# The first twelve expert pieces in full f32, with W1 fetched piece by piece, and their list made two slots earlier

### What does this kernel compute?

```
# x: (4, 32, 49, 128): 6272 tokens of 128 channels, f32
x = x + spiking_attention(ln(x))        # LIF neurons over T = 4 on q, k, v, the attention's y and the projection
t = x.reshape(tokens, 128)
xt = ln(t)
gate = softmax(xt @ Wg)                 # 8 experts
topv, topi = top_k(gate, 2); topv /= sum(topv) + 1e-6
for e in range(8):
    h = gelu(xt @ W1[e] + b1[e])        # 128 -> 512, f32
    out += (h @ W2[e] + b2[e]) * scores[:, e]     # 512 -> 128
t = t + out
```

### Which lines change?

The pieces 0 to 11 are multiplied by W1 in one f32 product in place of three fp32r ones. Their W1 (256 KB) is fetched by DMA per piece into parts of the H buffers that the recurrence has done with; ScalarE copies their turned rows from PSUM, and VectorE neither splits rows nor W1 for them. The list of the first 23 pieces is made in slot 14, one operation per point of the recurrence, where it was a chain at the head of slot 16. ScalarE's queue fetches the rows of pieces 0 and 1 at the end of slot 15. Eleven steps stand in slots 16 to 19 in place of ten, from point 4 of slot 17 on, and the loads of the whole W1 begin after block 10 in place of 11.

```diff
     EARLY_GATES = 4
     EARLY = -(-(2 * 128 * GATE_CUTS[EARLY_GATES] - E * (ROWS - 1)) // ROWS)
     B1_SLOT = 4
-    W1_FROM = 11
-    PAD_AT = 14
+    W1_FROM = 10
+    FETCHED = 2
+    PAD_AT = 15
...
     LAST_CUT = 4
     assert R * 4 <= FINISHED[0] and R * 6 <= FINISHED[1] and LAST == 6
-    STEP_AT = {(16, 20): 0, (17, 9): 1, (17, 15): 2, (17, 21): 3, (18, 9): 4, (18, 15): 5, (18, 21): 6,
-               (19, 9): 7, (19, 15): 8, (19, 21): 9}
+    STEP_AT = {(16, 20): 0, (17, 4): 1, (17, 10): 2, (17, 16): 3, (17, 22): 4, (18, 6): 5, (18, 14): 6, (18, 22): 7,
+               (19, 8): 8, (19, 15): 9, (19, 21): 10}
+    PRODUCTS_IN = {16: [0, 1], 17: [2, 3, 4], 18: [5, 6, 7], 19: [8, 9, 10]}
+    WHOLE = max(STEP_AT.values()) + 2
+    LIST_SLOT, LIST_AT = 14, 6
+    EARLY_LISTED = 3
     ONE_BANK = 12
...
         w1_low = [sb(f"w1_low{i}", [128, HID], F32R) for i in range(2)]
         rows_high = [sb(f"rows_high{i}", [128, ROWS], F32R) for i in range(2)]
         rows_low = [sb(f"rows_low{i}", [128, ROWS], F32R) for i in range(2)]
+        done_with = [H[i][:, 0:3].rearrange("p w s n -> p (w s n)")
+                     for i in ((BLOCKS - 3) % 3, (BLOCKS - 2) % 3, (BLOCKS - 1) % 3)]
+        w1_whole = [done_with[i // 2][:, i % 2 * HID:i % 2 * HID + HID] for i in range(DEEP)]
+        rows_whole = [done_with[2][:, i * ROWS:i * ROWS + ROWS] for i in range(2)]
         pad_rows = sb("pad_rows", [128, HALVES, PAYLOAD])
         twice_token = sb("twice_token", [128, TILES])
         gate = sb("gate", [128, 5, GR, E])
...
                 sp.dma_start(rows_in[j % DEEP][:], by_expert[bass.ds(start, ROWS), :]
                              .rearrange("(p a) c -> p a c", a=HALVES)).then_inc(piece_in[j % DEEP], 16)
+            def fetch_w1(j):
+                e = sp.value_load(piece_expert[0:1, j:j + 1], min_val=0, max_val=E - 1)
+                if j >= DEEP:
+                    sp.wait_ge(up_done, HB * (AHEAD + j - DEEP + 1))
+                sp.dma_start(w1_whole[j % DEEP], W1[bass.ds(e, 1), :, :].rearrange("e c h -> c (e h)")
+                             ).then_inc(w1_piece_in[j % DEEP], 16)
...
                         sp.wait_ge(scattered[i], sent_until(last + SENDING))
             for i in range(BLOCKS - 1):
+                if i == LIST_SLOT:
+                    sp.wait_ge(pieces_ready, EARLY_LISTED)
+                    sp.wait_ge(block_done, LIST_SLOT)
+                    for j in range(FETCHED):
+                        fetch_w1(j)
                 reshape_y(i)
                 if 0 <= i - W1_FROM < 4:
                     load_w1(i - W1_FROM)
-            sp.wait_ge(pieces_ready, 1)
+            sp.wait_ge(block_done, LIST_SLOT + 1)
+            for j in range(FETCHED, DEEP):
+                fetch_w1(j)
             scattered_until(EARLY_GATES)
-            for j in range(DEEP):
+            for j in range(FETCHED, DEEP):
                 fetch(j)
             reshape_y(BLOCKS - 1)
             for j in range(DEEP, EARLY):
                 fetch(j)
+                if j < WHOLE:
+                    fetch_w1(j)
                 if j == PAD_AT:
...
+                if j in (0, EARLY):
+                    act.wait_ge(pieces_ready, EARLY_LISTED + 1 if j else EARLY_LISTED)
+                e = expert_of_gelu[j] = act.value_load(piece_expert[0:1, j:j + 1], min_val=0, max_val=E - 1)
+                return e
+            def fetch_first():
+                act.wait_ge(pieces_ready, EARLY_LISTED)
+                for i in range(min(SENDING, EARLY_GATES)):
+                    last = max(g for g in range(EARLY_GATES) if g % SENDING == i)
+                    act.wait_ge(scattered[i], sent_until(last + SENDING))
+                for j in range(FETCHED):
+                    start = act.value_load(piece_start[0:1, j:j + 1], min_val=0, max_val=E * CAP)
+                    act.dma_start(rows_in[j][:], by_expert[bass.ds(start, ROWS), :]
+                                  .rearrange("(p a) c -> p a c", a=HALVES)).then_inc(piece_in[j], 16)
+            def copy_rows(j):
+                expert_for_gelu(j)
+                act.wait_ge(piece_turned, j + 1)
+                act.wait_ge(up_done, HB * (j + 1))
+                nc.scalar.activation(rows_whole[j % 2], PS[:, turn_bank(j), 0:ROWS],
+                                     ACT.Copy).then_inc(piece_copied, 1)
...
             def piece_on_act(j):
                 if j == 0:
                     act.wait_ge(b1_copied, 1)
+                if 0 < j < WHOLE - 1:
+                    copy_rows(j + 1)
                 gelu(j)
-                if j + AHEAD < PIECES:
+                if WHOLE <= j + AHEAD < PIECES:
...
                     mask_kv(slot - 1)
                 for it in ring[slot][0][1:]:
                     copy_item(it)
-                late_steps = steps_in(slot) if slot > BLOCKS else []
-                for k in late_steps[:1]:
-                    piece_on_act(k)
+                products = PRODUCTS_IN.get(slot, [])
+                if slot > BLOCKS:
+                    for k in products[:1]:
+                        piece_on_act(k)
+                elif products:
+                    copy_rows(0)
                 if slot >= 0:
                     for x_ in norms(slot):
                         spread(*x_)
                 if 1 <= slot <= BLOCKS:
                     copy_y(slot - 1)
                 if slot == BLOCKS:
-                    for j in range(AHEAD):
-                        round_w1(j)
-                for k in late_steps[1:2]:
+                    copy_rows(1)
+                    piece_on_act(0)
+                for k in products[1:2] if slot > BLOCKS else []:
                     piece_on_act(k)
                 if slot >= 0:
                     for x_ in norms(slot):
                         normalise(*x_)
                 for it in ring[slot][1]:
...
                 e = expert_of[j] = v.value_load(piece_expert[0:1, j:j + 1], min_val=0, max_val=E - 1)
+                if j < WHOLE:
+                    return
+                if j == WHOLE:
+                    v.wait_ge(w1_in, 16 * 4)
                 w1 = w1_rows[:, bass.ds(e * HID, HID)]
-                if j >= AHEAD:
-                    rows_up(j, b)
-                v.wait_ge(w1_rounded, j + 1)
+                rows_up(j, b)
+                v.wait_ge(w1_rounded, j - WHOLE + 1)
                 v.tensor_tensor(w1_low[b % 2][:], w1, w1_high[b % 2][:].bitcast(F32), ALU.subtract)
-                if j >= AHEAD:
-                    rows_down(j, b)
+                rows_down(j, b)
...
             def next_piece(j):
                 set_up(j + AHEAD, (j + AHEAD) % DEEP)
+                if j + AHEAD < WHOLE:
+                    set_target(j + AHEAD, (j + AHEAD) % DEEP)
                 add_b2(j)
-                set_target(j + AHEAD, (j + AHEAD) % DEEP)
+                if j + AHEAD >= WHOLE:
+                    set_target(j + AHEAD, (j + AHEAD) % DEEP)
             def piece_step(k):
                 if k == 0:
-                    v.wait_ge(w1_in, 16 * 4)
+                    v.wait_ge(pieces_ready, EARLY_LISTED)
                     for j in range(AHEAD):
                         set_up(j, j)
-                    for j in range(AHEAD):
-                        rows_up(j, j)
-                        rows_down(j, j)
                         set_target(j, j)
                 else:
                     next_piece(k - 1)
...
+                after = lambda *names: steps.wait(max(list_mark[n] for n in names))
+                have, full, skip = (count1[:, k] for k in (0, 1, 3))
+                expert, start = piece_f[:, 0, 0:EARLY], piece_f[:, 1, 0:EARLY]
+                if stage == 0:
+                    v.wait_ge(filled_ready, EARLY_GATES)
+                    list_mark["have"] = do(v.scalar_tensor_tensor(have, filled[:], -float(ROWS - 1), region[:], ALU.add,
+                                                                  ALU.subtract))
+                elif stage == 1:
+                    after("have")
+                    list_mark["tally"] = do(v.tensor_tensor(
+                        early_tally[:], counts_at[:].unsqueeze(1).to_broadcast([128, E, COUNTS]),
+                        have.unsqueeze(2).to_broadcast([128, E, COUNTS]), ALU.is_lt))
+                elif stage == 2:
+                    after("tally")
+                    list_mark["full"] = do(v.tensor_reduce(full, early_tally[:], AX.X, ALU.add))
+                elif stage == 3:
+                    after("full")
+                    list_mark["sums"] = do(v.tensor_tensor(early_tally[:, :, 0:E], upto[:], spread_to(full, E), ALU.mult))
+                elif stage == 4:
...
+                    list_mark["start"] = do(v.scalar_tensor_tensor(start, piece_no[:, 0:EARLY], float(ROWS), start,
+                                                                   ALU.mult, ALU.add))
+                elif stage == 12:
+                    after("expert")
```

(100 more changed lines are left out.)

9 lines of the change are left out of this document (1 added, 8 removed).

### Where does the old version spend its time?

The page is one execution under the profiler, slowest core; times in us unless marked ns, Lnnn a source line. Parts: engine busy times, 40 slices in busy tenths (PEclk is TensorE's granted clock), DMA queues, the critical chain, the costliest instruction groups (busy, mean ns, idle before and its releaser), DMA issues.

```text
span 462.1 us, 10016 instructions
## 1 busy us (share of the span) xinstructions
PE 330.8 (72%) x2628; PEld 276.8 (60%) x2628; DVE 365.5 (79%) x1461; ACT 288.4 (62%) x685; POOL 233.2 (50%) x239
## 2 busy tenths in 40 slices
PE   2756766756467476433297888889999999999860
PEld 2433434434244243221196878889999899999860
DVE  5599999999999979999788787855565655699652
ACT  3476775667575675544386588556566566798641
POOL 5000000038388138684563777777777556566560
PEclk9978867667577757775579999999999999999995
DMA  5921111111122104443431234423333226554815
GB/s 152 292 89 29 18 19 18 19 32 53 43 59 53 28 20 105 109 94 106 94 86 53 83 81 140 134 78 98 88 88 91 73 76 221 176 180 113 261 45 160
DMA packets 62230, 43.39 MB, mean 94 GB/s; under 512 B 29137, under 2 KB 56825, under 8 KB 62176
## 3 DMA queue, kind: packets, MB, share of 16 engines
q1 hardware_dynamic: 53728, 28.85, 24.7%
q0 software_dynamic: 6720, 12.97, 9.1%
q10 hardware_dynamic: 1728, 0.94, 0.7%
HBM read 22.09 MB, written 19.91 MB: 91 GB/s over the span
## 4 chain that ended last, share of the span: by engine, by line
DVE 44%; PE 34%; issue 6%; DMA 6%; ACT 5%; DVEq 2%; SPq 1%; POOLq 0%; POOL 0%; ACTq 0%
PE PS L1564 14%; DVE U L1318 7%; DVE H_all L1296 7%; DVE VV L1308 7%; PE PS L1548 4%; PE PS L1549 4%; PE PS L1550 4%; DVE stats L832 4%; PE PS L1418 2%; DMA H_all<-by_token 2%; DMA rows_in<-by_expert 2%; DVE spikes L1330 2%; PE PS L1533 2%; ACT XN L638 2%; DVEq L1100 1%
## 5 line engine op out<-in xcount | busy, mean ns | idle before, releaser
L594 POOL DMA_INDIRECT by_expert<-XG,place x98 | 111.4, 1137 | 156.1 <-DVE place L993 128.1
L579 POOL DMA_INDIRECT by_token<-osp,target x112 | 115.5, 1031 | 60.6 <-issue 60.0
L716 ACT ACTIVATE hid<-PS,b1c 128x256 f32<-128x256 f32 x224 | 88.0, 475 | 53.5 <-PE PS L1550 52.4
L1564 PE MATMUL PS<-W_s,hid 128*128 x896 | 108.8, 275 | 0.0
L1564 PEld LDWEIGHTS PS<-W_s,hid 128*128 128x128 f32 x896 | 104.6, 192 | 0.0
L1548 PE MATMUL PS<-rows_high,w_high 128*128 128x256 f32 x224 | 69.0, 308 | 7.5 <-DVE rows_low L1118 5.7
L1549 PE MATMUL PS<-rows_low,w_high 128*128 128x256 f32 x224 | 63.9, 285 | 0.0
L1550 PE MATMUL PS<-rows_high,w_low 128*128 128x256 f32 x224 | 63.7, 284 | 0.0
L1418 PE MATMUL PS<-xT,wT 128*128 128x392 f32 x96 | 55.9, 707 | 0.7 <-ACT xT L649 0.7
L1134 DVE TENSOR_TENSOR osp<-PS,b2b 128x256 f32<-128x256 f32 x56 | 23.7, 423 | 39.5 <-PE PS L1564 38.9
L1308 DVE SCALAR_TENSOR_TENSOR VV<-H_all 128x98 f32<-128x98 f32 (+3 forms) x206 | 53.3, 281 | 1.0
(11 more groups left out here) (193 smaller groups left out, 521.2 us busy)
## 6 DMA issues: line engine op xcount, KB each, us to landing
rows_in<-by_expert SPq DMA_DIRECT2D x56, 130.0 KB, 2.3
H_all<-by_token SPq DMA_DIRECT2D x4, 896.0 KB, 7.2
X<-in_x SPq DMA_DIRECT2D x7, 448.0 KB, 6.2
out<-X SPq DMA_DIRECT2D x6, 448.0 KB, 4.5
xT<-in_L_ffn_W SPq DMA_DIRECT2D x4, 512.0 KB
by_token<-osp,target POOLq DMA_INDIRECT x112
xT<-by_token SPq DMA_DIRECT2D x2, 896.0 KB, 10.4
y_rows<-y_cols SPq DMA_DIRECT2D x16, 98.0 KB, 4.4
```

Of the source, the lines that this page charges most:

```text
L579: pool.indirect_dma_start(by_token, bass.IndirectOffsetOnAxis(ap=target[b][:, a:a + 1], axis=0), rows_out[b][:, a, :], None, bounds_check= ...
L594: pool.indirect_dma_start(by_expert, bass.IndirectOffsetOnAxis(ap=place[g % SENDING][:, k, r:r + 1], axis=0), XG[g % SENDING][:, r, :], No ...
L716: nc.scalar.activation(hid[b][:, hb, :], PS[:, UP_BANK + hb, 0:ROWS], ACT.Gelu, bias=b1c[:, bass.ds(e * HB + hb, 1)]).then_inc(gelu_done, 1)
L1564: m = pe.matmul(PS[:, down_bank(j), a * 128:a * 128 + 128], hid[b % 2][:, hb, a * 128:a * 128 + 128], w2_rows[:, bass.ds(first * HB * C + ...
```

### What were the times without the change?

| what | before |
|---|---|
| median of 3 runs | 466.29 us (464.02 to 466.3) |
| the profiled execution | 464.17 us, span 462.1 us |
| busy share: PE, DVE, ACT, POOL | 72%, 79%, 62%, 50% |
| 200 to 220 us: PE, DVE, ACT busy; POOL transfers; clock | 7.0, 19.1, 8.5 us; 10; 0.55 |
| 220 to 240 us | 11.9, 15.5, 11.1 us; 12; 0.60 |
| 240 to 260 us | 17.3, 16.3, 14.6 us; 11; 1.00 |
| 260 to 280 us | 16.6, 15.8, 14.5 us; 16; 1.00 |
| 280 to 300 us | 16.8, 16.4, 13.2 us; 16; 1.00 |
| 320 to 340 us | 20.0, 11.5, 12.7 us; 16; 1.00 |
| 360 to 380 us | 19.0, 11.9, 12.1 us; 12; 1.00 |
| the first step of the pieces on VectorE (slot 16) | 226.3 to 231.7 us |
| TensorE, one piece from 303 us on: 2 transposes, 12 up, 16 down | 3.43 us: 0.22, 1.43, 1.78 us |
| the last block's y: store issued, transpose issued, read by VectorE | 226.2, 231.7, 240.3 us |
| first gathers issued; next piece's rows turned | 385.0 us; 397.6 us |

### Faster or slower?

Run time went down by 1.4%.

| | before | after |
|---|---|---|
| median | 465.56 us (4 runs, 464.02 to 466.3) | 459.15 us (4 runs, 457.98 to 461.11) |
| ratio | | 0.9864, 95% interval 0.983 to 0.9898 |
| span of the profiled execution | 462.1 us | 456.9 us |
| busy: PE, DVE, ACT, POOL | 72%, 79%, 62%, 50% | 73%, 76%, 63%, 51% |

The kernel became 6.3 us faster, by the ratio. The forecast was 14 us.

A forecast was written before the change was run, and what follows sets the result against it. VectorE was taken to order the first slots after attention, its relief moving pieces about 20 us earlier, with GpSimd's row transfers limiting what reaches the end to some 14 us: 466.3 - 14 = 452.5 us, range 446 to 460.

The forecast's parts named there:

- VectorE's relief: First slots after the attention blocks: work taken off VectorE, which orders everything there, lets the pieces run about 20 us earlier.
- GpSimd's full stretch: GpSimd's transfers without a pause, from the places of gate group 5, end of slot 17: expected to begin about 10 us earlier.
- the first step: VectorE's first step, 5.4 us with its waits, was to shrink to about 1 us.
- run 20 us earlier: Forecast claim, not a numbered run: by VectorE alone the pieces would come about 20 us earlier.
- TensorE's price: Up-products of a piece on TensorE: about 0.9 us in f32, where the three fp32r ones took 1.43 us.
- GpSimd at the first gather: Gather of the first shares waits for piece 37 to be sent: about 370 us, before 384; some 14 us come through.
- The extra step in the slots: VectorE's relief in the slots after the attention blocks makes room for one more piece there.
- The list: 4.1 us of chained VectorE operations at the head of slot 16, still costing about 2 us between the steps of slot 14.
- The other side: W1 transfers and ScalarE-TensorE waits in slot 17 cancel VectorE's gain: 467 us; within 0.5% 0.04, slower 0.03.

### Why the forecast had the direction right and twice the size

The main cause of the measured 6.3 us is that TensorE starts its piece work earlier: the first up-product (a piece times W1) runs at 224.2 us in place of 230.3 us, and from about 236 us on TensorE, not VectorE, paces the pieces. With the list made late again and the first fetches late, and everything else of the change kept, the first up-product came 4.7 us later and the kernel was 4.7 us slower (463.1 us, ratio 0.9966 against 0.9864): three quarters of the gain. What was kept there (the lighter VectorE, the f32 products, the W1 fetches, the extra step, and a first product still 1.5 us earlier than before) brings the remaining 1.6 us together. A second kernel fits: with the list alone moved, and every split still on VectorE, the first product also came at 228.8 us, and the gain was 1.2 us. So VectorE's lighter steps in the slots, less what TensorE's dearer products took back, bring no gain that these runs can tell from noise, except where they let the first product start.

The step that failed is the passing on of VectorE's relief. The forecast had 20 us of relief on VectorE and let 10 us of it through to the start of GpSimd's full stretch and 14 us to the end. It set no work of TensorE against it, which it counted as gaining too. With ten steps in the slots, as many as before, the slots ended 5.1 us earlier, and GpSimd's full stretch began 1.75 us earlier. Inside that step one term was mis-sized, TensorE's f32 product.

- **VectorE's relief, the step that failed.** The forecast took 1.5 us of splitting off each of nine or ten pieces, plus the list and the first step, and concluded that the pieces would run 20 us earlier. The work did go: VectorE was busy 13.9 us less between 220 and 280 us. But the slots ended only 2.4 us earlier, with one piece more in them. VectorE stopped being the engine that ends last, and a sum of its work says nothing past that point. Its waits for TensorE's down-products rose from 0.8 to 10.3 us, as TensorE was busy 54.5 of 60 us.
- **TensorE's price, the mis-sized term.** The forecast priced an f32 product of 128 columns at 0.11 us, from 16 records in 1.78 us. The source has 8 down-products per piece; each f32 product leaves two records, so one costs 0.22 us. The four f32 up-products of a piece measured 1.73 us, not 0.9 us: 0.30 us more than the three fp32r rounds, where 0.5 us less was expected. A page of the Trainium skill, "FP8 and Floating Point Precision", section "TensorE Precision Notes", says that true FP32 takes four passes through the array. This case's trace agrees roughly, if an fp32r product is one pass: a 256-column f32 product takes 0.43 us and an fp32r one 0.12 us, 3.6 times as much. What it costs here was measured by leaving out half of the columns, which is the price that the forecast had assumed. With the eight result buffers of the changed kernel it costs nothing (460.5 us at half the width, 459.2 us at the full one). With 14 buffers the half width took 454.9 us and the full width 458.7 us, ratios 0.9781 and 0.9877, or 4.5 us. So the price alone does not explain the miss: the changed kernel with up-products at the assumed price, and nothing else altered, took 460.5 us.
- **GpSimd at the first gather.** The forecast named GpSimd as the next limit there: its transfers would end at about 370 us, 14 us earlier. In the changed kernel GpSimd does not hold the gather. It has pauses of 1.2 us from 361.5 us on, and the first gathers were issued at 379.9 us, 5.1 us earlier than before. Its full stretch began 1.75 us earlier and not 10, since the places of group 5 come at the end of slot 17, which VectorE reaches behind TensorE's products.
- **GpSimd at the result buffers** is a wait that the forecast did not have. A piece may not set its targets (the rows that its results go to) until the piece eight before it is sent, and those sends stand behind the last scatters, until 304 to 306 us. In the changed kernel VectorE comes there just as the send lands, and does not wait. With half the width, pieces arrive 3.7 us earlier, VectorE waits 4.7 us for exactly this, TensorE idles 3.7 us and falls to its low clock of 1.2 GHz for a while (0.56 granted from 307.8 to 310 us), and the time does not move (460.5 us).
- **The extra step in the slots** was priced at one piece. With that step taken out again the kernel took 460.6 us (ratio 0.99 against 0.9864), inside the noise of the changed kernel: where TensorE paces both sides, moving a step across the border brings little.
- **The list** was priced at 2 us net. Moved alone, in the kernel before, it gave about 1 us (463.9 us, ratio 0.9975); the first product still came at 228.8 us, behind the splits.
- **The other side** (the W1 transfers hold the pieces back by as much as VectorE gains) did not happen: no wait of TensorE between 220 and 303 us is for a W1 transfer, though the DMA share between 220 and 260 us rose from 0.32 to 0.52 in the mean.

At the assumed price and without the buffer wall the kernel gained 2.2%, 10.2 us, not 14, and there the forecast's own limit holds: GpSimd ran without a pause from 247.5 us to the first gathers at 375.1 us, 9.9 us earlier than before. The forecast had 370 us, from 101 transfers at 1.28 us; in this stretch they took 1.34 us from start to start in the mean, and the gather also waits for the last of them to land.

What stays open: how far the order of the engines' programs in slots 16 and 17 holds them. With the ring item (an attention block's projection) put ahead of the first up-product nothing changed (459.7 us), as the wait moved on to the turned output, and TensorE itself idled 1.66 us for rows that ScalarE copied late. With the second product put into slot 17 the time rose to 467.2 us for a reason of its own, a 7.3 us wait behind ScalarE's normalising, most of it work of TensorE at the low clock. The low clock under the first products (3.75 us for four that take 1.73 us later) was seen and not tested. It ended with the early start: the granted clock was full from 228 us, where the kernel before had half until 236 us. No run separates the earlier clock from the earlier start, so the 4.7 us hold both.

### What carries over to other kernels?

Before a product's price is read from a group's count, divide the count by the products in the source: an f32 product can leave two records, and its price then doubles. When work is taken off the engine that ends last, sum the next engine's work over the same stretch (here TensorE, busy 45.7 of 60 us before the change and 54.5 after it) and take the larger; the rest of the relief turns into waits. And when a removed cost gives no gain, look for a ring of buffers behind it before calling the cost free: half the width brought nothing with 8 buffers and 4.5 us with 14.

### What did the runs show of the hardware?

An f32 product of 256 columns took 0.43 us at the full clock (2.4 GHz) and left two records; three fp32r products of the same shape took 0.36 us together, so splitting into high and low parts is the cheaper form on TensorE and costs VectorE and ScalarE the splits. After 3.7 us without work, the records of TensorE's products took 0.41 us where they had taken 0.28 us; the granted clock was 0.56 in the next 2.2 us, where it had been 1.00. GpSimd's indirect transfers came every 1.27 us as scatters, and every 1.34 us in the mean of a stretch of scatters and sends without a pause.
